# Empty slots of the routed tiles gather the row of their own position in place of row 0

## The diff under test

`tok` used to be the sum over the copies of 128*T + p', with T the copy's token tile and p' its place in it. Now the place's own number p is added for every slot, and the matrix that carried p' carries p' - pos in its stead (`offf`), so that p + (p' - pos) = p' for a filled slot with pos = p, and an empty slot is left with p. Filled slots gather the same rows as before. One scalar multiplication of 128x316 in each of the 16 steps becomes a product of two tensors, one of them float32 and broadcast.

```diff
--- before.py
+++ after.py
@@ -1280,7 +1280,8 @@
     slotf = AT("slotf", [128, 4, 16], F32, L + 13568)
     tm, ne, ntl, st = (AT(n, [128, 16], F32, L + 13824 + 64 * i)
                        for i, n in enumerate(("tm", "ne", "ntl", "st")))
-    posf, tilf = (AT(n, [128, 4, 16], F32, L + 14080 + 256 * i) for i, n in enumerate(("posf", "tilf")))
+    posf, tilf, offf = (AT(n, [128, 4, 16], F32, L + 14080 + 256 * i)
+                        for i, n in enumerate(("posf", "tilf", "offf")))
     ohp = AT("ohp", [128, 2, 4, 128], BF16, L + 4096)
     oht = AT("oht", [128, 2, 4, 2, NT], BF16, L + 4096 + 2048)
     ps = [cf.enter_context(nc.psum_tensor(f"ps{i}", [128, 512], F32)) for i in range(4)]
@@ -1744,6 +1745,9 @@
             e.scalar_tensor_tensor(out=posf[:], in0=tilf[:], scalar=-128.0, in1=slotf[:], op0=OP.mult,
                                    op1=OP.add)
             e.drain()
+            e.tensor_scalar(out=offf[:], in0=posf[:], scalar1=-1.0, scalar2=rc[:, 367:368], op0=OP.mult,
+                            op1=OP.add)
+            e.drain()
 
         def invert(T):
             if T >= 2:
@@ -1757,12 +1761,13 @@
             e.tensor_scalar(out=o[:, :, 1, :], in0=o[:, :, 0, :], scalar1=float(T), scalar2=None,
                             op0=OP.mult, op1=OP.bypass)
             e.drain()
-            e.tensor_scalar(out=o[:, :, 0, :], in0=o[:, :, 0, :], scalar1=rc[:, 367:368], scalar2=None,
-                            op0=OP.mult, op1=OP.bypass).then_inc(inv_ok, 1)
+            e.tensor_tensor(out=o[:, :, 0, :], in0=o[:, :, 0, :],
+                            in1=offf[:, :, T:T + 1].broadcast_to([128, 4, NT]), op=OP.mult).then_inc(inv_ok, 1)
 
         def tokens():
             e.wait_ge(inv_mm, 16)
-            e.tensor_copy(out=tef[:], in_=k.ps_lg[:, 0:NT])
+            e.tensor_scalar(out=tef[:], in0=k.ps_lg[:, 0:NT], scalar1=rc[:, 367:368], scalar2=None,
+                            op0=OP.add, op1=OP.bypass)
             e.drain()
             e.scalar_tensor_tensor(out=tef[:], in0=k.ps_lg[:, NT:2 * NT], scalar=128.0, in1=tef[:],
                                    op0=OP.mult, op1=OP.add)
```

## The program it belongs to

```python
topk_idx, w, _scores = _route(xf, router_w, correction_bias)        # K = 4 of E = 16
combine = jnp.zeros((S, E), xf.dtype).at[jnp.arange(S)[:, None], topk_idx].add(w)
g = jnp.einsum('sc,ech->esh', xf, gate_w)                           # c = 1024, h = 256
u = jnp.einsum('sc,ech->esh', xf, up_w)
hw = _silu(g) * u * combine.T[:, :, None]
routed = jnp.einsum('esh,ehc->sc', hw, down_w)
return (shared_out + routed).reshape(B, T, C)
```

## Baseline

| | |
|---|---|
| time, median of 3 (lowest to highest) | 1451.91 us (1443.74 to 1454.11) |
| the profiled execution's own time | 1460.97 us |
| its span, slowest core (all 8) | 1459.4 us (1416.4 to 1459.4) |
| TensorE, VectorE, ScalarE, GpSimd busy | 78%, 51%, 38%, 19% |
| gathers `xr<-y1b_sp,tok` of core 2 | 79, issued from 931.4 to 1228.9 us |

### One profiled run, no edit

How to read it: one execution, slowest core, us unless ns; L and a number is a source line. 1 busy time by engine, 2 the same in 40 slices (tenths; PEclk the granted TensorE clock), 3 DMA queues, 4 the chain that set the end, 5 groups by cost and what they waited for, 6 DMA issues and landing times. The chain is left out here.

```text
span 1459.4 us, 23214 instructions; the slowest of 8 cores (1416.4 to 1459.4 us)
## 1 busy us (share of the span) xinstructions
PE 1133.1 (78%) x6255; PEld 506.9 (35%) x6255; DVE 744.9 (51%) x1772; ACT 555.4 (38%) x1311; POOL 278.1 (19%) x306
## 2 busy tenths in 40 slices
PE   5699899888744655958878999888999993749781
PEld 2333333333221222323333444444555542314330
DVE  4036677668853373643743565323333331248876
ACT  2326466474532333426253111234555551111211
POOL 3011111111011002120222020122222220173410
PEclk9899999999556767979898999989999998778996
DMA  9989999997729996675777999597677779799995
GB/s 148 159 117 147 113 151 125 144 140 122 115 65 195 179 184 113 153 142 122 156 169 139 165 192 145 142 308 241 235 237 237 233 199 203 259 311 321 329 316 189
DMA packets 150265, 268.50 MB, mean 184 GB/s; under 512 B 23856, under 2 KB 77872, under 8 KB 150144
## 3 DMA queue, kind: packets, MB, share of 16 engines
q0 software_dynamic: 70432, 141.26, 56.0%
q1 hardware_dynamic: 79712, 125.74, 29.0%
HBM read 275.84 MB, written 91.75 MB: 252 GB/s over the span
## 5 line engine op out<-in xcount | busy, mean ns | idle before, releaser
L1481 PE MATMUL ps<-wxs,xT 128*128 x632 | 155.7, 391 | 4.2 <-DMA wxs<-wb_sp 3.1
L1553 PE MATMUL ps<-sdw,hsr 128*128 128x512 bf16 x512 | 126.4, 407 | 39.6 <-issue 26.4
L485 ACT ACTIVATE p_b<-ps_sc,mn_sb 128x128 bf16<-128x128 f32 x256 | 91.7, 363 | 141.4 <-DVE mn_sb L566 141.0
L1326 POOL DMA_INDIRECT xr<-y1b_sp,tok x79 | 75.0, 949 | 282.7 <-PE tr L1490 211.8
L1801 DVE TENSOR_TENSOR h<-sg,ps 128x256 bf16<-128x256 bf16 x79 | 33.3, 421 | 165.8 <-ACT sg L1577 163.6
L1481 PE MATMUL ps<-wxs,hT 128*128 x316 | 86.2, 398 | 37.6 <-DVE yb L1815 32.9
L235 POOL DMA_DIRECT2D ring<-x_all x64 | 45.1, 706 | 288.8 <-PE ps_pool L283 279.8
L1828 DVE SCALAR_TENSOR_TENSOR y1r<-cg,wk,y1r 128x1024 f32<-128x1024 f32 x64 | 82.2, 1285 | 18.8 <-DMA cg<-ys_sp,slotu 13.3
L1553 PEld LDWEIGHTS ps<-sdw,hsr 128*128 128x128 bf16 x512 | 51.8, 103 | 114.6 <-issue 64.0
L736 POOL TENSOR_TENSOR xres<-xres,outbrep 128x1024 f32<-128x1024 f32 x16 | 38.0, 2374 | 266.8 <-DMA xres<-x_own 266.7
L1590 ACT COPY yb<-ps 128x512 f32<-128x512 f32 x79 | 46.3, 586 | 110.1 <-DMA ys_sp<-yb 71.3
(11 more groups left out here) (229 smaller groups left out, 1976.9 us busy)
## 6 DMA issues: line engine op xcount, KB each, us to landing
ys_sp<-yb SPq DMA_DIRECT2D x79, 512.0 KB
ring<-x_all POOLq DMA_DIRECT2D x64, 512.0 KB, 10.2
wb_sp<-wx_in POOLq DMA_DIRECT2D x16, 768.0 KB, 9.2
wxs<-wx_in POOLq DMA_DIRECT2D x12, 768.0 KB, 40.0
xres<-x_own SPq DMA_DIRECT2D x16, 512.0 KB, 8.8
y_sp<-y1f SPq DMA_DIRECT2D x16, 512.0 KB, 7.4
hsr<-hs_sp SPq DMA_DIRECT2D x16, 512.0 KB
y1r<-y_sp SPq DMA_DIRECT2D x16, 512.0 KB, 12.1
```

The lines of the kernel that those rows point to most:

```text
L485: a = e.activation(out=p_b[:, G % 2, hh * 128:(hh + 1) * 128], in_=ps_sc[G % 2][:, hh * 256 + 128:hh * 256 + 256], func=AF.Exp, bias=mn_sb ...
L1326: e.indirect_dma_start(out=xr[i % 3][:], out_offset=None, in_=d["y1b_sp"], in_offset=bass.IndirectOffsetOnAxis(ap=tok[:, i:i + 1], axis=0) ...
L1481: m = e.matmul(out, x, wxs[at // 512][:, bass.DynSlice(off, 512)], start=start, stop=stop)
L1553: m = e.matmul(psd[T % 2][nh][:], hsr[:, T % 4, c, :], sdw[:, c, nh * 512:(nh + 1) * 512], start=(c == 0), stop=(c == 15))
```

## Expected

TensorE was taken as the limit up to 1200 us, slow one-row gathers after; 14 us, plus a few beside, less a few to TensorE's pace, made 15 us less: 1437 us, between 1424 and 1450.

## Measured

New time over old: 0.9846, so faster.

The changed kernel took 1431.97 us (median of 4, 1425.54 to 1448.88), against 1451.49 us for the kernel before (median of 4, 1443.74 to 1454.11). The ratio is 0.9846 with a 95% interval of 0.9811 to 0.9881: faster by 1.5%. In some executions, like the one of 1448.88 us here (0.85 to 0.86 on four cores, 0.88 to 0.89 on the others), the cores of one die have a lower granted clock and the kernel takes longer; all ratios in this document leave such executions out, while medians and ranges keep them.

What follows compares the result with a forecast made beforehand.

Steps and rivals of the forecast that it cites:

- its sum: From 1200 to 1230 us, 5.4 MB at 335 GB/s takes 16 us in place of 30; net 15 us less.
- The low rate: Wholly empty tiles, from roughly 1200 us: DMA engines 0.87 to 0.94 busy move only 159 to 221 GB/s, reading one place.
- strongest rival: Shared-weight loads in the same tiles cause the low rate, not row 0; nothing gained, 1454 us; no separate chance given.
- Partly empty tiles: Expert loop up to 1200 us: TensorE is the limit, so spreading their empty slots gives nothing.
- The VectorE work: Sixteen scalar multiplications (328 ns) become tensor products like the 485 ns one: 2.5 us in all, almost none showing.
- 14 us in the stretch of 1200 to 1230 us: Last, wholly empty tiles: 5.4 MB at 335 GB/s takes 16 us in place of 30, so 14 us go.
- a few more beside it: The stretch beside 1200 to 1230 us adds a few us of gain.
- TensorE's pace: Where TensorE's own pace, 3.4 us a tile, would then hold, a few us of the gain are taken back.
- The gain reaches the end: The last stage waits for the last store, so time saved in the expert loop shortens the whole kernel.

## Looking back

### Why the prediction was right, and where its sum fell short

The main cause is as forecast. In the 4 to 10 wholly empty tiles at the end of the routed stage each gather read one 2 KB row of the scratch 128 times, and such reads hold the DMA engines for long: from 1200 to 1230 us the engines of core 2, the slowest, were 0.87 to 0.94 busy and moved 159 to 221 GB/s, and after the change, from 1190 to 1220 us, 333 to 357 GB/s at 1.00 to 1.03. A MB of these gathers kept that core's engines busy for 11.0 us before and for 2.8 us after, while a MB of all other transfers took 3.2 and 3.0 us. With only those wholly empty tiles spread over rows 0 to 127 the ratio to the kernel before was 0.9898 (0.982 to 0.9977), and the routed stage took 317.3 us in the mean of the cores, beside 335.1 before and 317.7 with the full change.

- **The low rate comes from many reads of one place in memory, not from the loads of the shared weights.** Right. The forecast's strongest rival was that those loads, issued in the same tiles, made the rate low. With ten tiles in the middle of the stage made to read row 0, where no such load runs, the kernel took 1479.23 us (ratio 1.0156, interval 1.0064 to 1.0248), and core 2's DMA engines moved 155 GB/s at a share of 0.90 from 1050 to 1080 us. With the same ten tiles on rows 0 to 127 in the changed kernel it was 1444.43 us (ratio 0.9873, beside 0.9846 for the change alone), and 238 GB/s at 0.68. With row 128 in place of row 0 in the wholly empty tiles the ratio was 1.001 (0.9964 to 1.0056): it is the repetition, and not row 0 as a place.
- **Partly empty tiles give nothing, since TensorE is the limit up to 1200 us.** Right as far as the runs can tell. With only these spread the ratio was 0.999 (0.9952 to 1.0029). In the full change the DMA share of core 2 between 1100 and 1150 us went from 0.75 to 0.67 for the same 234 GB/s, while TensorE was busy for 49 of 50 us in both. What is not excluded is a small part near the end: with only the wholly empty tiles spread the ratio was 0.9898, 0.5% above that of the full change.
- **The VectorE work hardly shows.** Right. The new product took 492 ns where 485 was forecast, 2.6 us in 16 steps; the run with all of this work and without the gain was at 0.999.
- **14 us in the stretch of 1200 to 1230 us, a few more beside it, a few taken back by TensorE's pace: 15 us.** Right in mechanism, small in size. By the ratio 22 us went (17 to 27), by the medians 19.5; the routed stage alone is 17.4 us shorter in the mean of the cores and 20.5 on the core that the sum was made for. The term that was too small is the stretch beside it, which was set off against TensorE's pace. On that core the low rate reached from 1190 to 1240 us: 154, 159, 164, 221 and 242 GB/s by tens of microseconds, 9.4 MB in all. These are the ten microseconds just before and the ten just after the stretch that the sum was made for, in the kernel before:

```profile
...
1190.00:1200.00 10.00, 8.92 (x58) 4.37 (x56) 3.06 (x8) 5.09 (x8) 2.86 (x3) 1.00 0.78 154
...
1230.00:1240.00 10.00, 3.91 (x26) 1.91 (x23) 1.63 (x4) 2.12 (x4) 0.00 (x0) 0.95 1.01 242
...
```

At the 335 GB/s that the core reached later, all this takes 28 us in place of 50, so by this estimate 22 us were there to be had, and TensorE's pace took little of it back: 20.5 us went.
- **The gain reaches the end.** Right. The first gather of the last stage came 22.5 us earlier on core 1, and the last stage's gathers took 119.8 us in the mean where they took 120.5.

How the waits come about can be read in the run with row 0 in the middle tiles. The slow gather lands late (on core 2, from 1040 to 1100 us, after a median of 7.1 us against 4.0), but TensorE waited only 4.1 us for gathers there. The stores of results, which share the DMA engines, land late as well (6.7 us against 3.0): ScalarE waited 26.8 us for them in 8 tiles and VectorE 20.6 us in 8, and TensorE comes behind these copies. The stores themselves were no slower work: from 1050 to 1080 us a MB of them kept the engines busy for 2.4 us with row 0 and 2.5 us with rows 0 to 127, a MB of the gathers for 12.1 and 3.4 us. So the cost of a gather of padding showed up at a store.

What stays open is the mechanism in the memory. No run here tells whether it is a bank, a channel or something else that makes repeated reads of one row slow. The Trainium skill, "DMA: Bandwidth & Descriptors", section "Latency and other measured facts", tells of a related case: copies whose rows lie 512 KiB apart in HBM reach 207 GB/s and those whose rows lie 4 MiB apart 103 GB/s, and it infers, without calling it verified, that the streams meet on the same channel. No run here tried such a pitch.

### What to carry to other kernels

Padding that is gathered is not free, and the value that it defaults to matters: point it at rows that differ, and not all at row 0, above all where whole tiles are padding and the DMA engines are already full. Look for it in the profile as a stretch where the DMA share is near 1 and the GB/s are half of what the same share moves elsewhere; the wait may stand at another transfer than the one to blame, and the time that a MB of each queue keeps the engines busy tells which one that is. Size such a loss over the whole of the stretch with the low rate, tens of microseconds by tens, before anything is netted against it.

### What the runs showed of the hardware

- Gathers of one 2 KB row 128 times kept the DMA engines busy for 10.8 us per MB over the 8 cores at the end of the stage, gathers of 128 different rows for 3.1 us; with each row read 8 times it was 4.5 us. The other transfers took 2.9 to 3.0 us in all three.
- Such a gather cost 1.9 us more of the core's time in the middle of the stage (19.0 us for ten tiles), although there the DMA engines had about 0.3 of a 3.4 us tile to spare.
- The DMA share does not tell how much work is done: 155 GB/s stood beside a share of 0.90, and 357 GB/s beside 1.03.
- Gathering rows 0 to 127 in order took no less of the DMA engines' time than gathering a filled tile's scattered rows: core 2 from 1050 to 1080 us had 238 GB/s at 0.68 with such tiles there, and 236 GB/s at 0.66 with the tiles that the changed kernel has there otherwise.
